# Graph attention layer: queries in two float32r parts, spread onto edges by two matmuls instead of one float32 matmul

## The chip, the cores and the metric

The kernel runs on one core of one Trainium2 chip. The metric is the time of one execution on the device in microseconds (us). Before the change the median of three runs is 2868.89 us (2868.79 to 2871.28).

## What is computed

A graph layer with 12500 nodes, 200000 edges sorted by destination, 256 features and 8 heads of 32, followed by a residual and a layer norm. Cut to what matters:

```python
k = (h @ Wk.T + bk).reshape(n, H, DK)      # then k = k @ rel_att per head
q = (h @ Wq.T + bq).reshape(n, H, DK)
v = (h @ Wv.T + bv).reshape(n, H, DK)      # then v = v @ rel_msg per head
score = jnp.einsum('ehd,ehd->eh', q[dst], k[src]) * rel_pri / sqrt_dk
m = segment_max(score, dst)
ex = jnp.exp(score - m[dst])
attn = ex / segment_sum(ex, dst)[dst]
agg = segment_sum(v[src] * attn[:, :, None], dst)
y = (agg @ Wa.T + ba) * alpha + h * (1 - alpha)
out = layernorm(h + y)
```

The change is in how `q[dst]` is formed.

## The kernel before

A first part (until about 250 us) folds the weights, works out tables of windows, and projects all nodes to rows of keys and values, which it writes to memory (`kv_rows`). The second part is a loop over chunks of edges. A chunk has 128 partitions by G = 17 edges and belongs to one window of 128 destination nodes; there are 99 chunks, handled two to a turn of the program's loop because the buffers alternate. In this document a turn is one chunk.

Every engine has its own program with its order written out by hand. Semaphores join them, and no engine changes its order. Within a turn for chunk c (next1 is the chunk after it, next2 the one after that):

- **POOL** (L456 to L485) gathers the rows of keys and values of a later chunk by 17 indirect DMAs (L465, the indices are read from `src_l`), then makes the residual of chunk c in two steps, a scale (L476) and an add (L479). The add raises `res_done`.
- **SP** (L358 to L383) loads the indices of the chunk two ahead and, once `res_done` is up, the rows of x of its window (`xw`, L374), then stores the result of an earlier window.
- **PE** (L631 to L664) alternates `aggregate(c, q)` and `spread_q(next1, q + 2)` over nine pairs of edge groups q. `spread_q` (L564) multiplies the transposed one-hot of an edge group with the window's queries `qf`, which puts each edge's query next to it in PSUM; two banks alternate, and a bank is free when DVE has used it (`q_used`). After q = 3 it waits for `xw` of next2 and transposes it (L552), after q = 6 it makes its queries (L560), and at the end of the turn it spreads the first pair of next2, which waits for `q_done`.
- **DVE** (L1190 to L1228) first takes the running maxima of chunk c (two scans L1116 and L1120, then L1131 to L1154), and then, for q = 0 to 8, weighs the values (`weigh`, L1072, before each even q, five in a turn: four of 128x1024 and one of 128x256, both inputs in SBUF), multiplies keys with spread queries (`multiply`, L1009) and reduces to scores (L1017). Small steps of other chunks are put in between. At the end stands `window_q_in(next2)` (L999): one add of the bias to the queries in PSUM, into `qf` (L1002), which raises `q_done`.
- **ACT** makes the one-hots (L707, L712), copies the transposed ones out of PSUM into `onehotT` (L700), copies `xwT` (L692), and does exponentials and the layer norm (L747).

`lapped` counts a DVE instruction and `settle` waits until one that was counted is done; that is how DVE orders itself.

Of the kernel before, what the change touches and what calls it, by code (L numbers as in the profile page):

```python
# [22 lines left out]
ACT = mybir.ActivationFunctionType  # L23
AX = mybir.AxisListType
F32 = mybir.dt.float32
I32 = mybir.dt.int32

P = 128
G = 17
# [35 lines left out]
def gnn_program(nc, x, src, dst, Wk, bk, Wq, bq, Wv, bv, Wa, ba, rel_att, rel_msg, rel_pri, skip, out):  # L65
# [20 lines left out]
    with ExitStack() as ctx:  # L86
        def sb(name, shape, dt=F32):
            return ctx.enter_context(nc.sbuf_tensor(name, shape, dt))
# [71 lines left out]
        nwc = sb("nwc", [P, 2])  # L160
        kv = sb("kv", [P, 2, G, 2 * D])
        onehot = sb("onehot", [P, 2, G, P])
        onehotT = sb("onehotT", [P, 2, G, P])

        assert RC <= G * P
        cmp = onehotT[:, 0].rearrange("p g k -> p (g k)")
        drow = onehotT[:, 1].rearrange("p g k -> p (g k)").bitcast(I32)[:, 0:RC]
        same = sb("same", [P, G + 1])
        msk = sb("msk", [P, G + 1])

# [9 lines left out]
        mlT = sb("mlT", [H, 2, 2 * P])  # L180
        xw = sb("xw", [P, 2, D])
        xwT = sb("xwT", [P, D])
        qf = sb("qf", [P, 2, D])
        res = sb("res", [P, 2, D])
        prod = sb("prod", [P, 2, 4, D])
        score = sb("score", [P, H, G])
# [301 lines left out]
        def _(pe):  # L488
# [75 lines left out]
            def spread_q(c, q):  # L564

                if q == 0:
                    pe.wait_ge(q_done, c.done(credit=2))
                pe.wait_ge(q_used, c.done(per=NQ, credit=q + 1, back=NQ))
                g0, gn = PAIRS[q]
                if g0 % 4 == 0:  # L570
                    pe.wait_ge(oh_Tc, c.done(per=NT, credit=2 + g0 // 4 + 1, back=NT))
                for g in range(g0, g0 + gn):
                    last = nc.tensor.matmul(ps_q[(c.par + q) % 2][:, (g - g0) * D:(g - g0 + 1) * D],  # L573
                                            onehotT[:, c.par, g], qf[:, c.par], start=True, stop=True)
                last.then_inc(q_edge, 1)

            def transpose_onehots(c, t):
# [219 lines left out]
        def _(v):  # L797
# [126 lines left out]
            def lapped(ins):  # L924

                count[0] += 1
                ins.then_inc(dstep, 1)
                return count[0]

            def settle(c, k):  # L930

                v.wait_ge(dstep, c.done(per=K_DVE, credit=STEPS0 + k, back=K_DVE))
# [63 lines left out]
                v.tensor_scalar(mlc[:, :, :], bc(msk[:, 0:G + 1:G], 2, H), one_run[:, :], None, ALU.add)\  # L996
                    .then_inc(masks_ready, 1)

            def window_q_in(c):  # L999

                v.wait_ge(win_q, c.done())
                v.tensor_tensor(qf[:, c.par], ps_win[:, D:2 * D], bqb[:, :], ALU.add).then_inc(q_done, 1)  # L1002

            def multiply(c, q):

# [158 lines left out]
            for c in (c0, c0.next()):  # L1164
                masks_a(c)
                masks_b(c0)
                masks_c(c, c0)
                masks_d(c, c0)
                if c.off == 1:
                    v.wait_ge(mask_T, c0.done())  # L1170
                masks_e(c, c0)
                window_q_in(c)

            def score_groups(c, at, before, between):

                reduced = []
                for q in range(NQ):
                    before(q)
                    if q >= 4:
                        settle(at, reduced[q // 2 - 2])  # L1180
                    multiply(c, q)
                    between(q)
                    if q % 2 == 0 and q >= 2:
                        reduced.append(scores(c, q // 2 - 1))
                between(NQ)
                settle(at, scores(c, NT - 1))

            score_groups(c0, c0, lambda q: None, lambda q: None)
            K_DVE, STEPS0 = 32, count[0]
            n = turns(v)  # L1190
            with v.Fori(0, n) as i:
                for b in range(2):
                    c = Chunk(i, b)
                    prev, next1, next2 = c.prev(), c.next(), c.next().next()
                    count[0] = 0
                    maxima(c, c)

                    def before(q):
                        if q % 2 == 0:
                            weigh(c, q // 2)  # L1200
                        if q == 2:
                            masks_b(c)
                        if q == 4:
                            masks_e(next2, c)
                        if q == 6:
                            normalise_c(c)

                    def between(q):
                        if q == 0:
                            edges_b(next2, c)  # L1210
                        if q == 1:
                            masks_a(next2)
                            finish(prev)
                        if q == 2:
                            masks_c(next2, c)
                        if q == 3:
                            masks_d(next2, c)
                        if q == 4:
                            normalise_a(prev)
                        if q == 5:  # L1220
                            normalise_b(c)
                        if q == 6:
                            normalise_d(c)
                        if q == NQ:
                            window_q_in(next2)

                    score_groups(next1, c, before, between)
                    assert count[0] == K_DVE, count  # L1228
            end = Chunk(n, -1)
            at = Chunk(n, 0)  # L1230
# [36 lines left out]
```

## Time and profile before

| | |
|---|---|
| median of three runs | 2868.89 us |
| the profiled execution | 2871.8 us |
| its span, first to last instruction | 2870.0 us |
| PE busy | 2388.7 us (83%) |
| PE weight loads busy | 1830.1 us (64%) |
| DVE busy | 2365.6 us (82%) |
| ACT busy | 1727.7 us (60%) |
| POOL busy | 2079.5 us (72%) |

The busy time of POOL leaves out the short gap in front of each gather, which the profile lists as idle time whose end it puts down to "issue". Matmuls overlap their neighbours, so the start of one to the start of the next is a better measure of a matmul than its own duration. The granted clock of TensorE (PEclk) is 1.00 at 2.4 GHz and 0.50 at 1.2 GHz. All rows shown in this document are of the profiled execution.

### The profile page before, as it was taken

How to read it: one execution, taken by the hardware profiler on the slowest of the kernel's cores; microseconds unless marked ns; L12 is line 12 of the kernel's file. 1: busy time of each engine (PE TensorE's matmuls, PEld its weight loads, DVE VectorE, ACT ScalarE, POOL GpSimd, SP SyncE). 2: the span in 40 equal slices, each digit the busy share in tenths (PEclk: the TensorE clock that was granted, in tenths of full speed). 3: DMA queues.
4: the chain of work that ended last, by engine and by line, in shares of the span. 5: the costliest groups of instructions: out<-in, count | busy, mean ns of one | idle time of the engine just before them, and what ended most of it. 6: DMA issues, size and time to landing. Idle time of an engine off the chain costs nothing.

```text
span 2870.0 us, 49112 instructions
## 1 busy us (share of the span) xinstructions
PE 2388.7 (83%) x10825; PEld 1830.1 (64%) x10825; DVE 2365.6 (82%) x6123; ACT 1727.7 (60%) x4231; POOL 2079.5 (72%) x1907
## 2 busy tenths in 40 slices
PE   3998888888888888888888888888888888888886
PEld 2444666666666666666666666666666666666665
DVE  4334888888888888898898889888888898889886
ACT  0113666666666666666666666666666666666665
POOL 2003777787778778877877787777878787878774
PEclk9998999999999999999999999999999999999998
DMA  2555666666666666666666666666666666666665
GB/s 90 205 202 184 183 183 184 177 180 185 184 172 182 186 180 178 182 185 182 177 181 185 181 176 182 183 180 179 183 185 180 179 182 185 177 180 182 185 178 105
DMA packets 209904, 511.51 MB, mean 178 GB/s; under 512 B 62950, under 2 KB 89446, under 8 KB 209862
## 3 DMA queue, kind: packets, MB, share of 16 engines
q0 software_dynamic: 134784, 442.12, 55.0%
q1 hardware_dynamic: 68054, 43.59, 5.5%
q10 hardware_dynamic: 7056, 25.69, 2.2%
q14 instruction: 7, 0.06, 0.0%
q8 instruction: 3, 0.05, 0.0%
HBM read 472.52 MB, written 40.34 MB: 179 GB/s over the span
## 4 chain that ended last, share of the span: by engine, by line
POOL 42%; PE 35%; issue 12%; DMA 7%; ACT 1%; DVE 1%; SPq 0%; POOLq 0%; ACTq 0%; DVEq 0%
POOL kv L465 34%; PE bank L612 11%; PE bank L573 9%; DMA xw<-x 7%; PE bank L533 6%; POOL res L476 4%; POOL res L479 4%; PE bank L584 3%; PE bank L560 3%; PE bank L552 2%; ACT outb L747 1%; PE bank L524 1%; DVE onehotT L824 0%; SPq L374 0%; DMA onehotT<-dst,rowi 0%
## 5 line engine op out<-in xcount | busy, mean ns | idle before, releaser
L465 POOL DMA_INDIRECT kv<-kv_rows,src_l x1683 | 1845.9, 1097 | 732.4 <-issue 731.8
L612 PE MATMUL bank<-wv,onehot 128*128 128x273 f32 x3332 | 940.8, 408 | 0.6 <-DVE wv L1072 0.6
L573 PE MATMUL bank<-qf,onehotT 128*128 128x256 f32 x3370 | 915.0, 394 | 2.4 <-DVE prod L1009 2.0
L1009 DVE TENSOR_TENSOR prod<-kv,bank 128x512 f32<-128x512 f32 (+1 forms) x891 | 577.8, 649 | 293.1 <-PE bank L573 292.9
L573 PEld LDWEIGHTS bank<-qf,onehotT 128*128 128x128 f32 x3370 | 661.1, 199 | 129.4 <-DVE prod L1009 4.5
L612 PEld LDWEIGHTS bank<-wv,onehot 128*128 128x128 f32 x3332 | 635.2, 198 | 103.9 <-DVE wv L1072 1.0
L707 ACT ACTIVATE onehot<-iota_n,rel 128x128 f32<-128x128 f32 x1699 | 545.2, 389 | 36.2 <-PE bank L612 35.8
L1017 DVE TENSOR_REDUCE score<-prod 128x32 f32<-128x1024 f32 (+1 forms) x495 | 519.7, 1050 | 0.0
L1072 DVE TENSOR_TENSOR wv<-kv,wv 128x1024 f32<-128x1024 f32 (+1 forms) x490 | 516.3, 1054 | 0.0
L700 ACT ACTIVATE onehotT<-bank 128x512 f32<-128x512 f32 (+1 forms) x497 | 263.0, 529 | 234.8 <-PE bank L584 234.8
L712 ACT ACTIVATE onehot<-onehot,ones 128x512 f32<-128x512 f32 (+1 forms) x499 | 328.6, 658 | 16.2
L584 PE MATMUL bank<-ident,onehot 128*128 128x128 f32 x1691 | 280.7, 285 | 19.1 <-ACT onehotT L700 11.9
L584 PEld LDWEIGHTS bank<-ident,onehot 128*128 128x128 f32 x1691 | 216.0, 147 | 71.3 <-issue 37.0
L552 PE MATMUL bank<-ident,xw 128*128 128x128 f32 x200 | 50.3, 339 | 240.1 <-DMA xw<-x 238.7
L552 PEld LDWEIGHTS bank<-ident,xw 128*128 128x128 f32 x200 | 22.4, 156 | 280.0 <-issue 147.7
L692 ACT ACTIVATE xwT<-bank 128x256 f32<-128x256 f32 x100 | 38.4, 384 | 268.6 <-PE bank L552 268.6
L533 PE MATMUL bank<-wkv,xT 128*128 128x512 f32 x392 | 176.3, 593 | 0.3 <-ACT xT L674 0.3
L915 DVE TENSOR_TENSOR kvs<-bank,bkv 128x512 f32<-128x512 f32 x98 | 63.1, 686 | 128.8 <-PE bank L533 128.8
L602 PE MATMUL bank<-wa,tT 128*128 128x256 f32 x396 | 112.9, 408 | 46.8 <-ACT tT L716 46.8
L721 ACT ACTIVATE scratch<-yy 128x256 f32<-128x256 f32 x99 | 41.3, 417 | 181.0 <-DVE yy L1081 181.0
L674 ACT ACTIVATE xT<-bank 128x512 f32<-128x512 f32 x49 | 29.2, 597 | 199.5 <-DVE kvs L915 156.0
L740 ACT ACTIVATE wv<-dexp 128x136 f32<-128x136 f32 x98 | 43.2, 441 | 144.7 <-DVE dexp L1148 144.7
(185 smaller groups left out, 2610.8 us busy)
## 6 DMA issues: line engine op xcount, KB each, us to landing
kv<-kv_rows,src_l POOLq DMA_INDIRECT x1683, 3.7
kv_rows<-kvs ACTq DMA_DIRECT2D x49, 512.0 KB, 3.0
xw<-x SPq DMA_DIRECT2D x100, 128.0 KB, 2.0
result<-outb SPq DMA_DIRECT2D x99, 128.0 KB
xt<-x SPq DMA_DIRECT2D x49, 256.0 KB, 2.6
dst_l<-dst_pad SPq DMA_DIRECT2D x100, 9.5 KB
src_l<-src_pad SPq DMA_DIRECT2D x100, 8.5 KB
dst_pad<-dst SPq DMA_DIRECT2D x1, 781.2 KB
```

The source lines that it names most:

```text
L465: pool.indirect_dma_start(out=kv[:, c.par, g, :], out_offset=None, in_=kv_dram, in_offset=bass.IndirectOffsetOnAxis(ap=src_l[:, c.par, g:g ...
L533: last = nc.tensor.matmul(bank[2 + 2 * t.par + j][:, :], xT[:, t.par, (2 * j + kh) * P:(2 * j + kh + 1) * P], wkv[:, kh], start=(kh == 0), ...
L552: last = nc.tensor.transpose(ps_win[:, kh * P:(kh + 1) * P], xw[:, c.par, kh * P:(kh + 1) * P], ident[:, :])
L573: last = nc.tensor.matmul(ps_q[(c.par + q) % 2][:, (g - g0) * D:(g - g0 + 1) * D], onehotT[:, c.par, g], qf[:, c.par], start=True, stop=True)
L584: last = nc.tensor.transpose(ps_t[(c.par + t) % 2][:, (g - g0) * P:(g - g0 + 1) * P], onehot[:, c.par, g], ident[:, :])
L612: last = nc.tensor.matmul(ps_agg[:, 0:WX], onehot[:, c.par, g], wv[:, g], start=(g == 0), stop=(g == G - 1))
L700: nc.scalar.activation(onehotT[:, c.par, g0:g0 + gn].rearrange("p g k -> p (g k)"), src_bank[:, 0:gn * P], ACT.Copy).then_inc(oh_Tc, 1)
L707: last = nc.scalar.activation(onehot[:, c.par, g], iota_n[:, :], ACT.Abs, bias=rel[:, c.par, g + 1:g + 2])
L712: nc.scalar.activation(group, group, ACT.Relu, scale=-1.0, bias=ones[:, 0:1]).then_inc(oh_ready, 1)
L1009: v.tensor_tensor(prod[:, q // 2 % 2, g0 % 4:g0 % 4 + gn], kv[:, c.par, g0:g0 + gn, 0:D], ps_q[(c.par + q) % 2][:, 0:gn * D].rearrange("p ...
L1017: return lapped(v.tensor_reduce(score[:, :, g0:g0 + gn].rearrange("p h g -> p g h"), prod[:, t % 2, 0:gn].rearrange("p g (h d) -> p g h d" ...
L1072: v.tensor_tensor(w4[:, :, :, 0:DK], kv[:, c.par, g0:g0 + gn, D:2 * D].rearrange("p g (h d) -> p g h d", d=DK), bc(w4[:, :, :, DK], 3, DK) ...
```

## The change

The queries of a window are made as before, and then split into two parts of type float32r: the first is the sum rounded to that type by a copy, the second is what is left. Instead of one float32 matmul per edge group, `spread_q` issues two float32r matmuls that accumulate into the same PSUM columns. The transposed one-hots get the type float32r. The bias add moves up by one reduction; the copy and the subtraction follow after the next reductions. Two scratch areas of the preparation move from `onehotT` to `onehot`.

```diff
-        onehotT = sb("onehotT", [P, 2, G, P])
+        onehotT = sb("onehotT", [P, 2, G, P], F32R)
...
-        cmp = onehotT[:, 0].rearrange("p g k -> p (g k)")
-        drow = onehotT[:, 1].rearrange("p g k -> p (g k)").bitcast(I32)[:, 0:RC]
+        cmp = onehot[:, 0].rearrange("p g k -> p (g k)")
+        drow = onehot[:, 1].rearrange("p g k -> p (g k)").bitcast(I32)[:, 0:RC]
...
-        qf = sb("qf", [P, 2, D])
+        qf = sb("qf", [P, D])
+        qhl = sb("qhl", [P, 2, 2, D], F32R)
...
                 for g in range(g0, g0 + gn):
-                    last = nc.tensor.matmul(ps_q[(c.par + q) % 2][:, (g - g0) * D:(g - g0 + 1) * D],
-                                            onehotT[:, c.par, g], qf[:, c.par], start=True, stop=True)
+                    for part in range(2):
+                        last = nc.tensor.matmul(ps_q[(c.par + q) % 2][:, (g - g0) * D:(g - g0 + 1) * D],
+                                                onehotT[:, c.par, g], qhl[:, c.par, part],
+                                                start=(part == 0), stop=(part == 1))
...
-            def window_q_in(c):
+            def window_q_sum(c, at):
 
                 v.wait_ge(win_q, c.done())
-                v.tensor_tensor(qf[:, c.par], ps_win[:, D:2 * D], bqb[:, :], ALU.add).then_inc(q_done, 1)
+                mark["q"] = lapped(v.tensor_tensor(qf[:, :], ps_win[:, D:2 * D], bqb[:, :], ALU.add))
+
+            def window_q_high(c, at):
+
+                settle(at, mark["q"])
+                mark["q"] = lapped(v.tensor_copy(qhl[:, c.par, 0], qf[:, :]))
+
+            def window_q_low(c, at):
+                settle(at, mark["q"])
+                v.tensor_tensor(qhl[:, c.par, 1], qf[:, :], qhl[:, c.par, 0].bitcast(F32), ALU.subtract)\
+                    .then_inc(q_done, 1)
...
-                window_q_in(c)
-
-            def score_groups(c, at, before, between):
+                v.wait_ge(q_done, c.done(credit=1))
+                window_q_sum(c, c0)
+                window_q_high(c, c0)
+                window_q_low(c, c0)
+
+            def score_groups(c, at, before, between, at_end):
...
                 between(NQ)
-                settle(at, scores(c, NT - 1))
+                last = scores(c, NT - 1)
+                at_end()
+                settle(at, last)
...
+                        if q == 8:
+                            window_q_sum(next2, c)
                         if q == NQ:
-                            window_q_in(next2)
+                            window_q_high(next2, c)
 
-                    score_groups(next1, c, before, between)
+                    score_groups(next1, c, before, between, lambda: window_q_low(next2, c))
```

## Rows read from the trace of the kernel before

**Rows 1.** Groups by shape, 400 to 2800 us: busy us, mean ns; idle before, releaser
```profile
L465 POOL DMA_INDIRECT kv<-kv_rows,src_l x1559 | 1713.2, 1099 | 469.3 <-issue 469.0
...
L573 PE MATMUL bank<-qf,onehotT 128*128 128x256 f32 x3121 | 845.4, 393 | 0.0
...
L476 POOL TENSOR_SCALAR res<-xw,skc 128x256 f32<-128x256 f32 x92 | 101.1, 1099 | 3.4
L479 POOL TENSOR_TENSOR res<-res,bab 128x256 f32<-128x256 f32 x92 | 100.0, 1087 | 13.7
...
L989 DVE COPY runs<-msk 128x128 f32<-128x128 f32 x92 | 19.4, 211 | 0.0
```

**Rows 2.** Timeline of POOL, first turn shown: start us, duration us, instruction
```profile
1396.54 0.73 POOL L479 TENSOR_TENSOR res<-res,bab 128x256 f32<-128x256 f32 x1
...
1398.84 1.66 POOL L465 DMA_INDIRECT kv<-kv_rows,src_l  x1 [0.30 <-issue]
1400.80 1.01 POOL L465 DMA_INDIRECT kv<-kv_rows,src_l  x1 [0.30 <-issue]
...
1421.26 0.96 POOL L476 TENSOR_SCALAR res<-xw,skc 128x256 f32<-128x256 f32 x1
1422.37 1.33 POOL L479 TENSOR_TENSOR res<-res,bab 128x256 f32<-128x256 f32 x1
```

**Rows 3.** Timeline of DVE, the same turn
```profile
1398.40 1.21 DVE L1072 TENSOR_TENSOR wv<-kv,wv 128x1024 f32<-128x1024 f32 x1
...
1403.62 0.69 DVE L1009 TENSOR_TENSOR prod<-kv,bank 128x512 f32<-128x512 f32 x1 [3.94 <-PE bank L573]
...
1405.94 0.69 DVE L1009 TENSOR_TENSOR prod<-kv,bank 128x512 f32<-128x512 f32 x1 [0.43 <-PE bank L573]
...
1408.66 0.41 DVE L1002 TENSOR_TENSOR qf<-bank,bqb 128x256 f32<-128x256 f32 x1
...
1421.89 1.21 DVE L1072 TENSOR_TENSOR wv<-kv,wv 128x1024 f32<-128x1024 f32 x1
```

**Rows 4.** Timeline of PE, the same turn
```profile
1399.68 0.63 PE L552 MATMUL bank<-ident,xw 128*128 128x128 f32 x2 [3.13 <-DMA xw<-x]
...
1401.92 1.66 PE L573 MATMUL bank<-qf,onehotT 128*128 128x256 f32 x4
1403.42 0.60 PE L584 MATMUL bank<-ident,onehot 128*128 128x128 f32 x4
...
1404.78 1.02 PE L573 MATMUL bank<-qf,onehotT 128*128 128x256 f32 x4
1405.64 1.09 PE L612 MATMUL bank<-wv,onehot 128*128 128x273 f32 x4
```

**Rows 5.** Stretch: PE, PEld, DVE, ACT, POOL busy (instructions), PEclk, DMA share, GB/s
```profile
1401.20:1402.60 1.40, 1.40 (x5) 1.07 (x4) 0.00 (x0) 1.37 (x4) 1.09 (x2) 0.50 0.67 196
```

**Rows 6.** Timelines of POOL, DVE and PE, second turn shown
```profile
1448.91 1.33 POOL L479 TENSOR_TENSOR res<-res,bab 128x256 f32<-128x256 f32 x1
...
1473.70 1.34 POOL L476 TENSOR_SCALAR res<-xw,skc 128x256 f32<-128x256 f32 x1
1475.18 0.73 POOL L479 TENSOR_TENSOR res<-res,bab 128x256 f32<-128x256 f32 x1
...
1454.82 0.69 DVE L1009 TENSOR_TENSOR prod<-kv,bank 128x512 f32<-128x512 f32 x1 [0.66 <-PE bank L573]
...
1472.98 1.21 DVE L1072 TENSOR_TENSOR wv<-kv,wv 128x1024 f32<-128x1024 f32 x1
...
1452.56 0.43 PE L552 MATMUL bank<-ident,xw 128*128 128x128 f32 x2 [1.95 <-DMA xw<-x]
```

**Rows 7.** Timeline of POOL, first and last of the 55 long adds
```profile
402.04 1.33 POOL L479 TENSOR_TENSOR res<-res,bab 128x256 f32<-128x256 f32 x1
...
2783.41 1.33 POOL L479 TENSOR_TENSOR res<-res,bab 128x256 f32<-128x256 f32 x1
```

**Rows 8.** Timelines of POOL and DVE, a copy inside a gather
```profile
452.36 1.00 POOL L465 DMA_INDIRECT kv<-kv_rows,src_l  x1 [0.30 <-issue]
...
452.56 0.21 DVE L989 COPY runs<-msk 128x128 f32<-128x128 f32 x1
```

More of the change, by code:

```diff
@@ L25 @@
 F32 = mybir.dt.float32
+F32R = mybir.dt.float32r
 I32 = mybir.dt.int32
@@ L1185, in score_groups @@
                 between(NQ)
-                settle(at, scores(c, NT - 1))
-            score_groups(c0, c0, lambda q: None, lambda q: None)
-            K_DVE, STEPS0 = 32, count[0]
+                last = scores(c, NT - 1)
+                at_end()
+                settle(at, last)
+            score_groups(c0, c0, lambda q: None, lambda q: None, lambda: None)
+            K_DVE, STEPS0 = 34, count[0]
             n = turns(v)
```

## The prediction

> **What bounds the kernel now.** The page gives the turn: after a preparation the kernel runs 99 chunks in a loop. The first view to read is the groups of the steady stretch, 400 to 2800 us, for POOL [rows 1]. Gathers 1713.2 us, the fixed gap in front of each 469.3, the residual's scale 101.1 and its add 100.0, with 3.4 and 13.7 of gaps, make 2400.7 of 2400 us: POOL is never idle, and with 92 residuals in the stretch a turn is 26.1 us. TensorE, which the change relieves, has no such sum. It would follow that the change can give nothing, but 17 gathers at their shortest (1.00 + 0.30) and the two residual steps at their shortest (0.96 and 0.73 [rows 2, 6]) make only some 24 us. The rest must be gathers and residual steps that take longer than they need.
>
> The second view is POOL's timeline beside DVE's. The gather of 1398.84 took 1.66 [rows 2]; it started while DVE's weigh (L1072, both inputs in SBUF) ran from 1398.40 to 1399.61 [rows 3], and it ended at 1400.50, 0.9 us after the weigh. A POOL instruction that starts inside a weigh is held to the weigh's end. The same ends the turn. In the first turn shown the add started at 1422.37 inside the third weigh (1421.89, 1.21 long) and took 1.33 instead of 0.73 [rows 2, 3]. In the second turn shown it was the scale that started inside the third weigh (1472.98) and took 1.34, and the add after it took 0.73 [rows 6]. Of 92 turns 55 end the first way (first and last of them: [rows 7]) and 37 the second way. So a turn's end hangs on DVE: it comes 1.81 us after the third weigh starts in the first way (1421.89 to 1423.70), 2.93 in the second (1472.98 to 1475.91). I call them lock 1 and lock 2.
>
> The third view is what sets the third weigh. When the add is done, SP loads the next window's x, TensorE waits for it (3.13 us in the first turn [rows 4]), transposes, aggregates, spreads, and only then DVE goes on: its L1009 at 1403.62 had waited 3.94 [rows 3]. Call R the time from the add's end to this restart: 1397.27 to 1403.62 is 6.35 in the first turn, 1450.24 to 1454.82 is 4.58 in the second [rows 2, 3, 6]. From the restart to the third weigh DVE runs almost without a pause: 18.27 and 18.16. So a turn is R + 18.2 + 1.81 or + 2.93: 6.35 + 18.27 + 1.81 = 26.43, and 4.58 + 18.16 + 2.93 = 25.67. Weighted 55 to 37 that is 26.12, against the 26.1 counted. TensorE stands in this loop with the piece from x's arrival to the restart alone. Why is R 1.8 longer in the first turn? TensorE's clock: after the wait of 3.13 it was granted 0.50 from 1401.2 to 1402.6 [rows 5], and the two spread matmuls took 1.50 (1401.92 to 1403.42) instead of 0.86 (1404.78 to 1405.64) [rows 4]. In the second turn the wait was 1.95 [rows 6].
>
> **The change part by part.**
> Spreading. Today a float32 matmul is two records (3121 for 92 turns of 17), and four records take 0.86, so 0.215 for a record of 256 columns [rows 1, 4]. The trace shows no float32r. Upper bound: each of the two new matmuls costs a whole record, 0.43 a group, no gain. Lower bound: half a record, 0.107 each, 0.215 a group. I take the lower, since the change speaks of one pass each, and a record of today is long enough for two passes of 256 columns at 2.4 GHz (0.107 each); that saves 0.21 a group, 3.7 us of TensorE a turn. Off the loop it costs and gives nothing: of 17 groups only the one between x's arrival and the restart (two groups, L573 at 1401.92) is in R. At the low clock it goes from 1.50 to 0.85: R 6.35 to 5.7. At the full clock 0.86 to 0.43: R 4.58 to 4.15. What is late next there is the aggregation in front of it, unchanged.
>
> The clock. The four spreads that TensorE does before it waits for x (eight matmuls) save some 1.7 us, so the wait of 1.95 becomes up to 3.7 and that of 3.13 up to 4.9. At 3.13 the clock fell, so I expect the low clock in nearly all turns, sometimes falling late and so covering less of the piece. I take R = 5.4 in all turns (bounds 4.15 and 5.7). Thus the 37 turns that had R near 4.6 get a longer R; the 55 get a shorter one.
>
> DVE. The bias add is moved up, unchanged (0.41 [rows 3]). New are a copy and a subtraction of 128x256 in each turn. The copy: not below L989's 0.21 for 128 columns from SBUF [rows 1], not above the bias add's 0.41; I take 0.28, nearer to the copy. The subtraction: as the bias add, 0.41, bounds 0.3 and 0.5. In exchange the wait of 0.43 in front of L1009 at 1405.94 [rows 3] goes, as the spread it waits for comes 0.43 sooner. 0.28 + 0.41 - 0.43 is 0.26, less some overlap of neighbours: I take +0.2, so 18.4 from restart to third weigh (bounds 18.1 and 18.6). The third weigh then starts 5.4 + 18.4 = 23.8 us into the turn, against 24.6 and 22.7 today.
>
> Waits added. The copy waits for the sum and the subtraction for the copy; a reduction stands between each, so both are nearly free. Behind the subtraction in DVE's queue stands the first scan. q_done comes later by the reduction, the copy and the subtraction, about 1 us; TensorE's last spread of the turn waits for it, and TensorE's next work waits for the scans that stand behind the subtraction on DVE anyway: nothing. If that cover were gone it would cost the length of a spread, 0.43 us. ACT writes the transposed one-hots in another type: bounds -0.05 and +0.1 an instruction, taken as nothing, for ACT waits in front of them. The preparation's two scratch areas move to another buffer of the same shape: nothing. Before the loop 17 groups save 3.6 us and DVE adds 1.4, beside POOL's first 34 gathers of 1.3 us, which cover both. SP's and POOL's queues keep their order.
>
> The sum. With lock 1 a turn is 5.4 + 18.4 + 1.81 = 25.6, with lock 2 5.4 + 18.4 + 2.93 = 26.7. Which one is set by POOL: the scale starts 22.2 us (17 times 1.30) plus the time its gathers are held into the turn: 23.99 in the first turn, 23.46 in the second [rows 2, 6]. Before 23.8 gives lock 1, after it lock 2. So the new third weigh falls between the two arrivals seen today. As the weighs in front of it move by more than half a microsecond among gathers 1.3 us apart, held times change by up to a weigh. I take two turns in three with lock 1: 25.97 a turn, 0.15 less than 26.12. Over some 97 turns that is 14 us. The profiled execution took 2871.8 (span 2870.0), so 2857 or 2858; the median of the runs is 2.9 below it, 2868.9, so 2855.
>
> A rule that speaks against the copy: by the Trainium skill, page "SBUF — State Buffer", section "Who interferes with whom", a DVE copy from SBUF to SBUF may take both of DVE's ports and then shuts GpSimd out for its whole length, descriptor writing included. By it the copy could hold one gather a turn. Here the copy L989 ran at 452.56 inside the gather of 452.36, and that took 1.00 like any other [rows 8]; so in the sum I count nothing for it. That copy came early in its gather; a later one is not shown.
>
> **The rivals.** First, the other side: **lock 2 takes over**. Place: the scale against the third weigh. Price: 1.1 us for each turn that goes from lock 1 to lock 2. It decides from 47 turns in a hundred with lock 2 on (25.6 + 1.12 x = 26.12). At three in four a turn is 26.44, 0.32 more, about 2900 us. For it: a held time like that of the first turn shown brings the scale at 24.0, after 23.8. Against it: after such a turn the next gathers start at another phase. Chance 0.23.
> Second, **it evens out**: 40 to 52 turns in a hundred with lock 2, within 5 us of before, 2866 to 2873. Chance 0.15.
> Third, the copy holds a gather by 0.28, the scale comes that much later, and half the turns go to lock 2: 26.2, about 2875 to 2880. Against it [rows 8]. Chance 0.06.
> Fourth, **float32r saves nothing** (0.43 a group): R stays, DVE's 0.69 is added, 26.6 in the first kind of turn, some 2900; if each part took a full 0.43, TensorE would need 7.3 us more a turn than now, of which the 3 us it waits cover less than half: some 3250. Chance 0.06.
> My forecast, faster by 6 to 50 us: 0.50.
>
> **How the numbers follow.** A measurement of this kernel tells 0.2% (5.7 us, 0.06 us a turn) from no change. Faster 0.50, within it 0.15, slower 0.23 + 0.06 + 0.06 = 0.35. The range leaves out one in ten at each end: 2825 is nearly all turns with lock 1 (25.67), 2893 is seven in ten with lock 2 (26.37). The forecast's own range is 2825 to 2863.
>
> **What would show it.** Right: spread groups of 0.21 a matmul group at the full clock; TensorE's wait for x longer by over a microsecond, with the low clock behind it in nearly all turns; DVE restarting 5.2 to 5.7 us after the add's end; the third weigh 18.2 to 18.6 later; POOL still without idle time; more than half of the adds at 1.33. Wrong: residual steps that both take their shortest (no lock, the turn's end then no longer hangs on DVE); a restart near 4.2, which means the clock held; gathers of 1.2 to 1.3 around the new copy; a spread group still at 0.43.

## The result, and the profile after

The changed kernel takes 2893.74 us (median of 5 runs, 2886.43 to 2899.12), the kernel before beside it 2870.5 (2868.79 to 2871.73): a ratio of 1.0083, 95% interval 1.007 to 1.0096. It is slower by some 23 us, where 14 us less were forecast. The profiled execution took 2899.12 us with a span of 2897.3.

First the groups of instructions of the changed kernel from 400 to 2800 us, for POOL, then PE, then DVE (busy us, mean ns, idle before and releaser):

```profile
L467 POOL DMA_INDIRECT kv<-kv_rows,src_l x1542 | 1730.6, 1122 | 469.0 <-issue 460.4 <-DVE wv L1086 6.7 <-ACT outb L751 1.8
L478 POOL TENSOR_SCALAR res<-xw,skc 128x256 f32<-128x256 f32 x91 | 94.6, 1039 | 3.4
L481 POOL TENSOR_TENSOR res<-res,bab 128x256 f32<-128x256 f32 x91 | 89.7, 986 | 13.5
...
L576 PE MATMUL bank<-qhl,onehotT 128*128 128x256 f32 x3082 | 692.1, 347 | 86.5 <-DVE qhl L1015 86.5
...
L554 PE MATMUL bank<-ident,xw 128*128 128x128 f32 x182 | 50.9, 372 | 330.0 <-DMA xw<-x 330.0
...
L1006 DVE TENSOR_TENSOR qf<-bank,bqb 128x256 f32<-128x256 f32 x91 | 38.4, 422 | 32.0 <-PE bank L562 32.0
L1015 DVE TENSOR_TENSOR qhl<-qf,qhl 128x256 fp32r<-128x256 f32 x91 | 37.9, 417 | 0.0
L1011 DVE CAST qhl<-qf 128x256 fp32r<-128x256 f32 x91 | 29.0, 319 | 0.0
```

POOL is as full as before: 1730.6 + 469.0 + 94.6 + 3.4 + 89.7 + 13.5 = 2400.8 of 2400 us, but there are 91 residuals in it and not 92, so a turn is 26.4 us where it was 26.1. The mean gather went from 1.099 [rows 1] to 1.122 us, the two residual steps together from 2.19 to 2.03. Call **held** what POOL's instructions take above their shortest (gather 1.00, scale 0.95, add 0.73). A turn of the kernel before has 17 x 0.099 + 0.149 + 0.357 = 2.19 us of it; a turn of the changed one 17 x 0.122 + 0.089 + 0.256 = 2.42. The 0.23 us more, over 99 turns, are 23 us, of the 27 us by which the two profiled executions (2871.8 and 2899.12) differ: nearly the whole loss, in one sum.

By place in the turn, the first gather is held 0.47 us on average where it was 0.09 and the twelfth 0.32 where it was 0.03; the second and third together are held 0.43 where it was 0.75. Sorted by the DVE instruction that runs when POOL's starts, only 0.07 of the 0.23 stands beside weighs; another 0.07 stands beside the new subtraction (L1015), and the rest beside other instructions of DVE. The rest of this text asks where this comes from.

Next one turn of POOL, from the residual in front of it to the residual at its end (start us, duration us, instruction):

```profile
1092.84 0.95 POOL L478 TENSOR_SCALAR res<-xw,skc 128x256 f32<-128x256 f32 x1
1093.94 0.73 POOL L481 TENSOR_TENSOR res<-res,bab 128x256 f32<-128x256 f32 x1
1094.85 2.13 POOL L467 DMA_INDIRECT kv<-kv_rows,src_l  x1 [0.18 <-issue]
1097.29 1.01 POOL L467 DMA_INDIRECT kv<-kv_rows,src_l  x1 [0.30 <-issue]
...
1105.22 1.32 POOL L467 DMA_INDIRECT kv<-kv_rows,src_l  x1 [0.30 <-issue]
...
1110.78 1.84 POOL L467 DMA_INDIRECT kv<-kv_rows,src_l  x1 [0.30 <-issue]
...
1119.72 0.95 POOL L478 TENSOR_SCALAR res<-xw,skc 128x256 f32<-128x256 f32 x1
1120.82 0.72 POOL L481 TENSOR_TENSOR res<-res,bab 128x256 f32<-128x256 f32 x1
1121.98 1.67 POOL L467 DMA_INDIRECT kv<-kv_rows,src_l  x1 [0.43 <-issue]
```

and four weighs and the subtraction of DVE in it (the third weigh of one turn, then the first, third and fourth of the next):

```profile
1094.81 1.21 DVE L1086 TENSOR_TENSOR wv<-kv,wv 128x1024 f32<-128x1024 f32 x1
...
1104.96 0.41 DVE L1015 TENSOR_TENSOR qhl<-qf,qhl 128x256 fp32r<-128x256 f32 x1
...
1110.52 1.22 DVE L1086 TENSOR_TENSOR wv<-kv,wv 128x1024 f32<-128x1024 f32 x1
...
1117.56 1.21 DVE L1086 TENSOR_TENSOR wv<-kv,wv 128x1024 f32<-128x1024 f32 x1
...
1121.48 1.21 DVE L1086 TENSOR_TENSOR wv<-kv,wv 128x1024 f32<-128x1024 f32 x1
```

Against the two turns shown of before [rows 2, 6] the end is new: scale and add both take their shortest. Of the changed kernel's 91 turns 44 end like this, 38 with a long add and 9 with a long scale; before it was 1, 55 and 36 (the prediction counted that one with the long scales). It comes about in two ways, and the rows show one of each. In 19 of the 44 turns the third weigh (1094.81) starts only when the residual is over; it then catches the next turn's first gather, which starts 0.04 us after it and takes 2.13. In the other 25 the third weigh (1117.56) starts 4 us before the add's end; the residual then runs between two weighs, and the fourth weigh (1121.48) catches the next turn's first gather (1121.98, 1.67 us). In all of the 44 the first gather after is long, 1.87 us on average where it is 1.08 elsewhere. The twelfth gather (1110.78, 1.84 us) starts inside the first weigh, the eighth (1105.22, 1.32 us) inside the new subtraction. Of 27 gathers that start inside the subtraction, 18 take 1.32 or 1.33 us; 16 start inside the new copy, and they take 1.02 to 1.05.

Last TensorE's timeline, a spread at the full clock and one behind a long wait for x:

```profile
1099.75 0.85 PE L576 MATMUL bank<-qhl,onehotT 128*128 128x256 f32 x4
1100.44 1.08 PE L616 MATMUL bank<-wv,onehot 128*128 128x273 f32 x4
...
1123.82 0.69 PE L554 MATMUL bank<-ident,xw 128*128 128x128 f32 x2 [5.36 <-DMA xw<-x]
1124.30 2.03 PE L616 MATMUL bank<-wv,onehot 128*128 128x273 f32 x4
1125.74 1.44 PE L576 MATMUL bank<-qhl,onehotT 128*128 128x256 f32 x4
1126.98 1.06 PE L588 MATMUL bank<-ident,onehot 128*128 128x128 f32 x4
```

and the stretch behind that wait (busy us of PE, PEld, DVE, ACT, POOL, then PEclk, DMA share, GB/s), which answers to [rows 5]:

```profile
1124.30:1127.00 2.70, 2.70 (x10) 2.23 (x10) 0.00 (x0) 2.27 (x6) 2.09 (x3) 0.50 0.69 194
```

Two groups are spread in 0.69 us (1099.75 to 1100.44) where four float32 records took 0.86 [rows 4]; at the granted clock of 0.50, which is 1.2 GHz, in 1.24 where it was 1.50. The wait for x grew from 219.4 us in 92 turns (2.38 each) to 330.0 in 91 (3.63), and the clock of the whole run fell from 0.958 to 0.914: the low clock comes in 85 of 91 turns, where it came in 55 of 92.

The time of e9 in the table below is the median of eight of its ten executions; the two that were disturbed are left out.

### The profile page after: what moved, and what is told of

It is laid out like the page before. It is cut to its first block, busy times and chain, and to the rows that moved or that the text cites. A ratio compares the mean times of both kernels' runs of the same rounds, so it can differ in the third digit from the quotient of the medians.

```text
span 2897.3 us, 49510 instructions
## 1 busy us (share of the span) xinstructions
PE 2168.8 (75%) x10825; PEld 1703.5 (59%) x10825; DVE 2406.2 (83%) x6323; ACT 1734.3 (60%) x4231; POOL 2103.2 (73%) x1907
## 4 chain that ended last, share of the span: by engine, by line
POOL 44%; PE 31%; issue 14%; DMA 7%; ACT 2%; DVE 1%; POOLq 0%; SPq 0%; ACTq 0%; DVEq 0%
POOL kv L467 38%; PE bank L616 11%; DMA xw<-x 6%; PE bank L535 6%; PE bank L576 5%; PE bank L588 4%; POOL res L478 4%; POOL res L481 3%; PE bank L562 3%; PE bank L554 2%; ACT outb L751 2%; PE bank L526 1%; DVE onehot L828 0%; SPq L376 0%; PE bank L515 0%
## 5 line engine op out<-in xcount | busy, mean ns | idle before, releaser
L467 POOL DMA_INDIRECT kv<-kv_rows,src_l x1683 | 1884.2, 1120 | 737.6 <-issue 728.6
L616 PE MATMUL bank<-wv,onehot 128*128 128x273 f32 x3332 | 991.9, 426 | 0.8 <-DVE wv L1086 0.8
L576 PE MATMUL bank<-qhl,onehotT 128*128 128x256 f32 x3370 | 756.6, 347 | 95.4 <-DVE qhl L1015 93.8
L616 PEld LDWEIGHTS bank<-wv,onehot 128*128 128x128 f32 x3332 | 642.1, 210 | 95.3 <-DVE wv L1086 1.0
L576 PEld LDWEIGHTS bank<-qhl,onehotT 128*128 128x128 f32 x3370 | 555.4, 205 | 210.5 <-issue 133.4
L704 ACT ACTIVATE onehotT<-bank 128x512 fp32r<-128x512 f32 (+1 forms) x497 | 262.5, 528 | 161.1 <-PE bank L588 161.1
L588 PE MATMUL bank<-ident,onehot 128*128 128x128 f32 x1691 | 301.4, 303 | 9.1 <-ACT onehot L716 7.8
L588 PEld LDWEIGHTS bank<-ident,onehot 128*128 128x128 f32 x1691 | 227.7, 155 | 41.3 <-issue 16.9
```

Source lines behind the costliest of these rows:

```text
L467: pool.indirect_dma_start(out=kv[:, c.par, g, :], out_offset=None, in_=kv_dram, in_offset=bass.IndirectOffsetOnAxis(ap=src_l[:, c.par, g:g ...
L588: last = nc.tensor.transpose(ps_t[(c.par + t) % 2][:, (g - g0) * P:(g - g0 + 1) * P], onehot[:, c.par, g], ident[:, :])
L616: last = nc.tensor.matmul(ps_agg[:, 0:WX], onehot[:, c.par, g], wv[:, g], start=(g == 0), stop=(g == G - 1))
L704: nc.scalar.activation(onehotT[:, c.par, g0:g0 + gn].rearrange("p g k -> p (g k)"), src_bank[:, 0:gn * P], ACT.Copy).then_inc(oh_Tc, 1)
```

## The experiments

**Held** in the table is worked out as above, from POOL's groups between 400 and 2600 us; the clock is the profiled run's. The time is the median of several executions, and the profiled one lies up to 13 us from it (e11), so held time and time agree only roughly.

| run | what it is | us | ratio to before, 95% | held, us a turn | clock |
|---|---|---|---|---|---|
| before | | 2870.5 | 1 | 2.19 | 0.958 |
| after | | 2893.74 | 1.007 to 1.0096 | 2.41 | 0.914 |
| e1 | DVE's work alone | 2876.27 | 1.0007 to 1.0029 | 2.13 | 0.963 |
| e2 | the new spread alone | 2893.32 | 1.0055 to 1.0097 | 2.39 | 0.908 |
| e3 | after, sum and split late | 2900.39 | 1.0086 to 1.0129 | 2.45 | 0.923 |
| e4 | after, residual in mid-turn | 2828.17 | 0.9822 to 0.9867 | 1.93 | 0.910 |
| e5 | before, residual in mid-turn | 2883.15 | 1.0029 to 1.0058 | 2.52 | 0.973 |
| e6 | after, wait filled (6) | 2863.76 | 0.9966 to 0.9995 | 1.95 | 0.972 |
| e7 | e2, wait filled (6) | 2869.78 | 0.9991 to 1.0012 | 2.08 | 0.954 |
| e8 | before, wait filled (6) | 2839.14 | 0.9873 to 0.9906 | 1.72 | 0.995 |
| e9 | after, wait filled (10) | 2865.47 | 0.9957 to 1.0004 | 1.85 | 0.969 |
| e10 | e2, wait filled (10) | 2878.33 | 1.0001 to 1.0025 | 2.03 | 0.978 |
| e11 | e7, spread padded | 2884.29 | 1.0024 to 1.0062 | 2.06 | 0.970 |
| e12 | e4, both waits filled | 2852.97 | 0.9915 to 0.9948 | 2.10 | 0.978 |
| e13 | before, weigh as a copy | 2771.97 | 0.9641 to 0.9673 | 1.05 | 0.971 |
| e14 | after, weigh as a copy | 2784.82 | 0.9682 to 0.9715 | 1.22 | 0.943 |
| e15 | after, one copy more on DVE | 2880.01 | 1.0015 to 1.0058 | 2.07 | 0.920 |
| e16 | after, two copies more | 2905.51 | 1.0109 to 1.0142 | 2.44 | 0.914 |
| e17 | before, weigh as a reduction | 2695.26 | 0.938 to 0.9412 | 0.24 | 0.988 |
| e18 | after, weigh as a reduction | 2704.44 | 0.9414 to 0.9446 | 0.35 | 0.942 |

The order of the held times is not quite that of the times: e5 is held longest and is still 11 us ahead of the changed kernel.

e2 and what is built on it, e7, e10 and e11, round the queries and add them twice, so that DVE has no split to make.

**The change in two halves.** e1 has the changed DVE, its results unused, and the float32 spread:

```
-  for part in range(2):
-      matmul(..., onehotT[:, c.par, g], qhl[:, c.par, part], start=(part == 0), stop=(part == 1))
+  matmul(..., onehotT[:, c.par, g], qf[:, c.par], start=True, stop=True)
```

e2 has the opposite half: DVE as before, `qf` and `onehotT` of type float32r, and two matmuls of one and the same `qf` a group. e3 puts the bias add back to its old place and makes the whole split behind the last reduction.

> All of the change on VectorE (the earlier bias add, the copy, the subtraction), but the spread stays one float32 matmul from the unsplit queries. Theory A (VectorE's path from its restart to the third weigh grew by 0.7 us a turn, and POOL is held by it): as slow as the changed kernel or slower, 2885 to 2930 us, path 18.9 to 19.3 us, granted clock back near 0.95. Theory B (the loss is TensorE's clock, which falls because TensorE now waits longer for x): about as before, 2865 to 2875 us, since TensorE's work is as before.

> The spread as in the changed kernel (two float32r matmuls a group), VectorE as before: the bias add writes float32r, and both matmuls read that one part, so the queries are rounded and doubled. Theory A: not slower than before, 2830 to 2872 us, although the granted clock falls to 0.90 to 0.93. Theory B: as slow as the changed kernel, 2885 to 2900 us.

> The changed kernel with the bias add back where it stood, the copy and the subtraction behind the last reduction. Theory A: the wait of 0.45 us for the queries goes, two short waits for results come (0.1 to 0.2 us together), the path is 0.2 to 0.3 us shorter; the time moves, by up to 25 us, more likely down (2865 to 2895 us). Theory B: nothing that the clock sees is changed, 2888 to 2900 us.

e1 loses 5 us, e2 nearly all, 2893.32. So the half in which TensorE does less is enough for a loss of this size, and DVE's longer path alone costs little: from the restart to the third weigh e1 takes 19.23 us on average, where before takes 18.51 and e2 18.47. That the changed kernel loses in the same way as e2 is not shown. In e2 only 3 of 91 turns end with both residual steps at their shortest, the rest half and half with a long scale and a long add; in the changed kernel it is 44. e3, which gets rid of the early bias add, is no better than the change, and lies just past theory B's range, outside theory A's. In e2's groups from 400 to 2800 us one sees TensorE's gain go into its wait:

```profile
L466 POOL DMA_INDIRECT kv<-kv_rows,src_l x1546 | 1720.5, 1113 | 468.2 <-issue 456.4 <-DVE wv L1075 10.4 <-ACT outb L750 1.5
...
L553 PE MATMUL bank<-ident,xw 128*128 128x128 f32 x182 | 56.3, 407 | 368.6 <-DMA xw<-x 368.6
```

368.6 us in 91 turns are 4.05 a turn. The restart of DVE comes 5.55 us after the add's end in nearly every turn (spread 0.23); before, 36 turns had it near 4.5 and 40 near 6.0. And the turns that restart near 4.5 were the shorter ones: in the trace of before they were held 1.90 us and took 25.86, those near 6.0 were held 2.34 and took 26.32.

**Residual in mid-turn, and the wait filled.** e4 moves POOL's scale and add behind the 12th gather, e5 does the same to the kernel before:

```
   .then_inc(gat[c.par][q], 16)
+  if mid is not None and q == 5:
+      residual(mid)
```

e6 to e8 put constant matmuls ahead of TensorE's wait, with 6 in the loop, e9 and e10 with 10:

```
-  pe.wait_ge(xw_in[c.par], c.landed())
   pe.wait_ge(q_done, c.done(credit=1))
+  for _ in range(6):
+      nc.tensor.matmul(ps_win[:, 0:D], ident[:, :], wq[:, 0], start=True, stop=True)
+  pe.wait_ge(xw_in[c.par], c.landed())
```

> The changed kernel with POOL's residual placed after the 12th of the 17 gathers instead of behind the last. x of the next window is then there when TensorE asks for it. Theory A: the restart no longer hangs on the end of POOL's turn, TensorE's wait for x goes to nothing, the clock goes back to 0.95 or more, and a turn is POOL's own 24 us plus what the weighs hold, 0.8 to 2 us: 2750 to 2860 us. Theory B: the clock is up, so the loss goes, but not more: about 2870 us. If VectorE is the bound once nothing is waited for, POOL shows idle time and the time is over 2860 us.

> The kernel before with both residual steps of POOL moved up behind the 12th gather of the turn, as in the run of the changed kernel that took 2828.17 us. The load of x then starts earlier, so TensorE should wait for it about 1.6 us a turn (151.0 us over 93 turns there) in place of 2.4. Theory C (the change loses because TensorE waits longer for x and then runs at 1.2 GHz in nearly every turn): with the wait short in both kernels the loss is gone, and this kernel is equal to 2828 or slower, 2828 to 2850. Rival (the change loses by VectorE's longer work, in whatever order): this kernel is faster than 2828 by what the change lost before, 20 to 30 us, 2798 to 2810.

> The changed kernel with six float32 matmuls of 256 columns by constant operands ahead of TensorE's wait for x, their results overwritten at once: 6 x 0.43 = 2.6 us at 2.4 GHz, inside a wait of 3.63 us a turn. Nothing else waits for them. Theory C (low clock after the wait): the granted clock rises from 0.914 to 0.95 or more, the time from the add's end to VectorE's restart falls from 5.2 us to 4.6 or less, and the kernel is faster than the changed one by 15 to 60 us: 2835 to 2878. Rival (the phase of VectorE's weighs against POOL's gathers sets the time, whatever the clock): within 8 us of 2893.7, or slower where the six matmuls reach past x's landing.

> The run with the two-pass float32r spread alone and VectorE's work as before (2893.32 us, clock 0.908, 5.55 us from the add's end to the restart, wait for x 4.05 us a turn), with the same six matmuls ahead of the wait. Theory C: the clock returns to 0.95 or more, the restart comes at 4.6 us or sooner, and the time falls to 2835 to 2870, under the changed kernel with the six matmuls, since VectorE's path from the restart to the third weigh is 18.48 us here and 19.16 there. Rival (phase, not clock): 2885 to 2905.

> The kernel before with the same six matmuls. Its wait for x is 2.38 us a turn, shorter than the 2.6 us of the six matmuls, so that in part of the turns they end after x has landed. Theory C: the restarts at 6.35 us, which follow a low clock, become rare, and the time falls by 10 to 40 us, 2830 to 2860, less what the six matmuls reach past x. Rival (phase): 2866 to 2885, with the clock up and the time not.

e4 came out in theory A's range, but not for its reason: the clock stayed at 0.910, and TensorE still waited 151.0 us for x. Filling the wait gives back 30 us in the changed kernel (e6), 24 in e2 (e7), and 31 in the kernel before (e8). In e8 every turn restarts 4.53 us after the add (spread 0.05) and 91 of its turns end with a long scale; its groups from 400 to 2800 us:

```profile
L465 POOL DMA_INDIRECT kv<-kv_rows,src_l x1582 | 1708.3, 1080 | 485.6 <-issue 483.2 <-DVE wv L1074 2.4
L476 POOL TENSOR_SCALAR res<-xw,skc 128x256 f32<-128x256 f32 x93 | 121.6, 1307 | 3.5
L479 POOL TENSOR_TENSOR res<-res,bab 128x256 f32<-128x256 f32 x93 | 68.3, 734 | 13.8
...
L554 PE MATMUL bank<-ident,xw 128*128 128x128 f32 x186 | 40.7, 300 | 38.4 <-DMA xw<-x 38.4
```

But all three kernels gain alike, so the difference between them stays: the old spread with the wait filled is 25 us ahead of the changed kernel with it and 31 ahead of e2 with it (at clocks of 0.995, 0.972 and 0.954). And e5 fell outside what either theory expected: the move that takes 66 us off the changed kernel makes the kernel before 13 us slower. An edit whose sign depends on the kernel it is made to has no price of its own.

**Clock or phase.** e9 and e10 fill more. e11 puts one more matmul ahead of each pair of groups in e7, to make the new spread as long as the old. e12 fills both of e4's waits.

> The changed kernel with ten constant matmuls ahead of the wait for x in place of six: 4.3 us, against the 2.6 us of six and the 1.7 us a turn that were still waited with them (157.0 us over 93 turns), so that TensorE is busy up to x's landing and the clock reaches 0.99 as it did in the kernel before with six (0.995, 2839.14 us). Theory C (the low clock is the whole of the change's loss, and VectorE's longer work costs the 5 us of the first run): 2835 to 2850. Theory D (the clock is a part only; the faster spread and the lost wait move VectorE's weighs and multiplies against POOL's instructions, and POOL is held longer): 2853 to 2872, turns unequal, the gathers' mean above 1.085 us where the kernel before with six matmuls has 1.080.

> The two-pass spread alone, VectorE's work as before, with ten constant matmuls ahead of the wait (with six: 2869.78 us, clock 0.954, 2.2 us a turn still waited). Theory C: clock 0.99 and the time of the kernel before with its clock up, 2832 to 2845. Theory D: clock 0.99, restart at 4.1 us after the add's end in place of 4.53, and yet 2850 to 2875, since the earlier third weigh falls beside another of POOL's instructions: lock above 2.93 us in many turns.

> The two-pass spread alone with six constant matmuls ahead of the wait, and in each spread one more float32r matmul ahead (its result overwritten at once): five of 0.17 us, 0.86 us a pair, as long as the two float32 matmuls of the kernel before. It differs from the kernel before with six matmuls only in the kind of the spread's instructions. Theories C and D both: the time returns to 2839, 2832 to 2848, clock 0.98 or more, turns of 25.8 us. Rival E (the float32r instructions themselves, by more weight loads or another claim on a shared resource, and not their speed, cost the time): 2858 to 2875.

> The changed kernel with POOL's residual behind the 12th gather (2828.17 us, clock 0.91), three constant matmuls ahead of the wait for x (1.6 us a turn there) and six ahead of the wait for the split queries (2.7 to 2.9 us in two turns of its trace): TensorE is busy in both waits. Theory C: the clock rises above 0.97 and the time falls by 15 to 30 us, 2798 to 2813. Theory D: the clock rises too, and the time goes either way with the place of the weighs, 2810 to 2850.

Theory C falls. e10 restarts at 4.18 us with little spread, sooner than e8's 4.53, and is held 2.03 us, more than e8's 1.72. The held time sits at other places: in e8 the second gather is held 0.51 us on average and the scale 0.36, in e10 the first gather 0.75 and the twelfth, fourteenth and seventeenth 0.31 to 0.36 each. e12 has a higher clock than e4 (0.978 for 0.910) and is 25 us slower. Theory D named the direction of e10, whose median lies 3 us above its bounds. The time of e9 is within D's bounds, but e9 decides little. Its wait for x is gone (5.4 us in all), and its held time of 1.85 us lies between e8's 1.72 and e6's 1.95; but its restarts come 4 to 15 us after the add, and POOL, full in the other kernels, waits for DVE (400 to 2800 us):

```profile
L467 POOL DMA_INDIRECT kv<-kv_rows,src_l x1561 | 1691.5, 1084 | 498.9 <-issue 465.9 <-DVE rel L958 23.2 <-DVE wv L1088 9.8
```

e11 missed: 2884.29, not 2839. Its timeline of TensorE at the full clock says what the pad did (L576 is the added matmul, L580 the four of the pair):

```profile
1420.68 0.48 PE L576 MATMUL bank<-qf,onehotT 128*128 128x256 f32 x1
1421.00 0.64 PE L580 MATMUL bank<-qf,onehotT 128*128 128x256 f32 x4
1421.47 1.09 PE L620 MATMUL bank<-wv,onehot 128*128 128x273 f32 x4
```

The first float32r matmul, which follows float32 ones, takes 0.32 us (1420.68 to 1421.00), the four after it 0.47, so 0.118 each. Five take 0.79, not 0.86, the restart came near 4.2 in many turns, and TensorE still waited 174.8 us for x. So the padded spread is not the old one, and the run does not decide between a spread's speed and its kind. Whether a spread of exactly 0.86 us would bring 2839 back was not tried.

**Taking the holds away.** e13 and e14 make each weigh a copy, e17 and e18 a reduction over an axis of length one; e15 and e16 leave the changed kernel whole and add one or two copies of a constant tile ahead of DVE's first scan:

```
-  v.tensor_tensor(w4[:, :, :, 0:DK], kv[...], bc(w4[:, :, :, DK], 3, DK), ALU.mult).then_inc(w_ready, 1)
+  v.tensor_copy(w4[:, :, :, 0:DK], kv[...]).then_inc(w_ready, 1)                    # e13, e14
+  v.tensor_reduce(w4[:, :, :, 0:DK], kv[...], AX.X, ALU.add).then_inc(w_ready, 1)   # e17, e18
```

```
+  v.tensor_copy(late[:, 0], wq[:, 0])     # e15; e16 also late[:, 1], wq[:, 1]
   maxima(c, c)
```

> The kernel before with each weigh as a copy of its values, one input from SBUF in place of two; the multiplication by the weights is left out. Theory H (POOL is full, and the whole difference between the kernels is how long its instructions are held to the end of a weigh: 1.83 us a turn in the kernel before, 1.90 in the changed one, of 2.19 and 2.41 us a turn above the free lengths 1.00, 0.95 and 0.73 us): the holds go, gathers fall to 1.00 to 1.03 us, and the time falls by 92 x 1.83 = 168 us, 2660 to 2725. Rival (the time is set by VectorE's and TensorE's chain, and POOL's long instructions only fill the time that it leaves): gathers short, but POOL then idle and the time within 40 us of 2870.

> The changed kernel with the same copy in place of each weigh, the weights left out. Theory H: the time falls to within 10 us of the kernel before with the copy, since the change then has nothing left to lose by: 2660 to 2730. Rival (the loss lies in the clock or in VectorE's longer path): it stays 20 to 30 us behind that kernel.

> The changed kernel with one more VectorE instruction a turn, a copy of a constant 128x256 tile ahead of the first scan, some 0.3 us of pure delay. Rival A (VectorE's path sets the turn): 92 x 0.3 = 28 us slower, about 2920. Theory H (the holds are set by where weighs and POOL's starts meet): the mean hold changes by up to 0.3 us a turn in either direction, 2866 to 2920, and it does not grow with the delay.

> The same with two such copies, some 0.6 us of delay a turn. Rival A: about 2950. Theory H: 2860 to 2930, not in line with one copy; the times of all kernels stand in the order of their holds on POOL.

> The kernel before with each weigh as a reduction over an axis of length one: its values from SBUF are passed on, the multiplication by the weights is left out. One input from SBUF and about the length of the weigh (the reductions of the scores over 1024 elements take 1.05 us, a weigh 1.06), so VectorE's path stays as it is; beside those reductions POOL's instructions are held 0.02 us a turn, beside the copies of the run before this one 0.75, beside the weighs 1.83. Theory H: the holds by weighs go, 1.83 x 92 = 168 us less, 2690 to 2730. Rival: as long as VectorE's path is, so is the turn, 2830 to 2880.

> The changed kernel with the same reduction in place of each weigh, the weights left out. Theory H: with the holds by weighs gone (1.90 us a turn) the two kernels differ by less than 8 us, 2685 to 2735. Rival (low clock or longer path): the changed kernel stays 20 us or more behind.

e15 is the plainest: work added to DVE's path, and the kernel is 14 us **faster** than the changed one; with twice as much it is 12 us slower. Rival A, a price per microsecond of DVE's path, is out.

The copies were a poor replacement, and e13 and e14 missed their ranges by 47 and 55 us. A copy of 1024 elements took 0.67 us and POOL's instructions were still held beside it, 0.75 and 0.64 us a turn; e14 is 13 us behind e13, between the 10 of theory H and the 20 of its rival. Beside the reductions next to nothing was held. The groups of e17 from 400 to 2600 us, and then e18's:

```profile
L465 POOL DMA_INDIRECT kv<-kv_rows,src_l x1539 | 1558.7, 1013 | 473.5 <-issue 425.9 <-DVE wv L1072 45.2 <-ACT outb L747 2.4
L1072 DVE TENSOR_REDUCE wv<-kv 128x1024 f32<-128x1024 f32 (+1 forms) x452 | 473.2, 1047 | 0.0
L476 POOL TENSOR_SCALAR res<-xw,skc 128x256 f32<-128x256 f32 x90 | 86.8, 965 | 3.3
L479 POOL TENSOR_TENSOR res<-res,bab 128x256 f32<-128x256 f32 x90 | 65.7, 730 | 13.3
```

```profile
L467 POOL DMA_INDIRECT kv<-kv_rows,src_l x1531 | 1561.1, 1020 | 471.1 <-issue 429.2 <-DVE wv L1086 33.0 <-ACT outb L751 8.8
L1086 DVE TENSOR_REDUCE wv<-kv 128x1024 f32<-128x1024 f32 (+1 forms) x451 | 472.5, 1048 | 0.0
L478 POOL TENSOR_SCALAR res<-xw,skc 128x256 f32<-128x256 f32 x90 | 86.5, 961 | 3.3
L481 POOL TENSOR_TENSOR res<-res,bab 128x256 f32<-128x256 f32 x90 | 65.6, 729 | 13.4
```

The weigh's place is taken by an instruction of its length (1.047 us against 1.05), and the gather falls to 1.013 and 1.020, the residual steps to their shortest, both kernels to about 2700: 173 us under before, 189 under the changed kernel. What is left between them is 9.2 us (a little over the 8 expected), and 99 turns of the 0.11 us by which they are still held differently are 11. So the holds beside weighs are worth 6% of this kernel's time, and without them 9 us of the 23 between the kernels are left. As every other instruction shifts too, this does not tell which of the holds made the 23. The sum is not exact either: 1.95 us a turn less held time in e17 would be 193 us over 99 turns, and 173 came.

## Why the prediction was wrong

**What bounds the kernel** stood: POOL without idle time, a free turn of some 24 us, the rest held time. From this the text should have drawn its sum. It made one instead from DVE's chain, "a turn is R + 18.2 + 1.81 or + 2.93", and here its steps part. That its two turns gave 26.12 was in part luck: in the trace of before the path from restart to third weigh is 18.51 us on average, not 18.2, and the turns with lock 1 restart at 5.96, not 6.35.

- **Spreading.** 0.215 a group was taken, 0.43 the other bound; it is 0.345 (0.69 for two): 0.32 us for the first float32r matmul and 0.118 for each of three more make 0.67. Mis-sized inside its bounds.
- **The clock and R.** Right. The wait for x grew by 1.25 us a turn, the low clock came in 85 of 91 turns, and R is 5.21 on average, where 5.4 was taken; 65 of 91 turns lie between 5.2 and 5.9, the others mostly near 4.2 and 4.6.
- **DVE.** The copy took 0.319 (0.28 taken), the subtraction 0.417 (0.41). But the wait of 0.43 that was to go did not: in front of the multiply behind the restart DVE waits 0.62 us on average, where it was 0.57 before, and its waits apart from the restart are 1.04 us a turn before and after. The bias add, moved up, now waits for the queries in 72 of 91 turns (32.0 us). From the restart to the third weigh are 19.16 us, outside the bounds 18.1 to 18.6: 0.65 more than before, where 0.2 was taken.
- **The lock: the step that failed.** "Before 23.8 gives lock 1, after it lock 2", and "two turns in three with lock 1: 25.97". With 5.21 + 19.16 the third weigh comes 24.4 us into the turn on average, where 23.8 was taken, but it has no one place: in 19 of 91 turns it comes after the residual is over, 25.8 us in, and in 25 ahead of the residual, 22.9 us in. The sum had neither outcome: the turn's end seems free, and the next turn's first gather pays. That a residual with both steps at their shortest would prove the locks wrong was said, and it is what one sees. Also the sum took the held time of the 17 gathers as given, and that rose by 17 x 0.023 = 0.39 us a turn while the residual's fell by 0.16.
- **The rivals.** "Lock 2 takes over", 2900 us, has the time nearly right by luck and the mechanism wrong: only 9 turns have lock 2. The copy holds no gather by 0.28 (1.02 to 1.05 us for those that start inside it); beside the subtraction, which no rival named, 18 of 27 gathers are held by 0.32. float32r does save time on TensorE. A turn's end with both steps free was among none of the rivals.
- **The range.** 2893 fell short by 0.7 us. Its upper end was the price of lock 2 in seven turns of ten, with a path of 18.4.

What the runs put in its place: POOL is full, so the time is its free instructions plus holds, to about a tenth of what the holds change (e17 and e18), and the changed kernel's holds are 0.23 us a turn longer. The new spread alone is enough for as much (e2, 2.39 held). What goes with it is seen in the traces: TensorE waits longer for x, its clock falls in nearly every turn, and the turns that restarted near 4.5 us and were held least become few. That these are the cause in the changed kernel is argued, not shown; its holds sit elsewhere than e2's, and part of them stands beside the new subtraction. That the low clock as such is the loss is not shown: with the clock mostly given back the old spread is still 25 to 31 us ahead, though e10 restarts DVE sooner than e8. A restart at 4.53 us and one at 4.18 put the weighs beside other instructions of POOL; no run set the restart alone, so what each place costs stays open.

Of the versions that leave nothing out, e4 (2828.17 us, 1.5% under before) and e8 (2839.14) gain most. Much of their gain too is held time: for e4 0.48 us a turn against the changed kernel, 48 of 66 us. Filling the waits on top of e4 (e12) gave less than e4 alone.

## What to carry to other kernels

Where an engine is full and another engine's instructions hold it up, its time is its free instructions plus the holds; add the holds up over all its instructions, not at the turn's end alone. An edit that only moves the other engines changes the holds by phase, with a sign that its size does not give: here 0.3 us more work on DVE gained 14 us and 0.6 lost 12. The large gain here came from removing the hold, by an instruction of the same length that does not cause it (tried only with the multiplication by the weights left out); for a change that only shifts things, give both signs nearly even chances.

## What the runs showed of the hardware that was not expected

- Three DVE instructions over the same 128x1024 values hold POOL's gathers quite differently: the weigh, with two inputs in SBUF, 1.83 and 1.90 us a turn in the two kernels; the copy 0.64 to 0.75, and it is shorter (0.67 us); the reduction next to nothing (gathers of 1.013 us), though it is as long as the weigh. The Trainium skill, page "SBUF — State Buffer", section "Who interferes with whom", says that a DVE instruction with two SBUF inputs contends with a GpSimd (POOL) instruction that reads SBUF, that a copy can contend with GpSimd too, and that a reduction on trn2 never does. By that rule the weigh is the one to replace, as the gathers read their indices from SBUF, and these runs agree (1.83, 0.75 and next to nothing). The prediction weighed that section's word on the new copy of 256 elements; what mattered is its word on the weigh.
- float32r matmuls of 256 columns came every 0.118 us in a row, but the first, which follows float32 ones, took 0.32 (e11). The 0.69 us of four in the changed kernel fits one such start each time.
- A kernel with a higher clock of TensorE was slower: e12 against e4, 0.978 for 0.910 and 25 us more. The matmuls that raised the clock shift the rest too, so the clock itself is not shown to be the reason.
